# Cross-attention of a five-stage transformer block: four heads a step instead of two, written out

## The edit

`cross_attention` is written anew; the other stages are untouched (three conditions in the shared `LN` class now also take written-out group numbers).

- Four heads (two pairs) a step, four steps an entry. The scores fill four banks. The order on PE in a step `m`: scores; values of the step before; (step 1: half a projection;) keys of the next step's first pair; second keys; turn of the first half; a product of v (step 1: keys); (step 2: the next entry's context; some steps: two query products;) turn of the second half; a product of v (step 1: the other half of the projection).
- Keys, v, query and context products use the score banks once their exponentials are done, and one bank `PJ` which the projection shares. The keys are kept for two steps, probabilities for one; the split context is kept twice.
- The output projection is three passes of F32R: Wo2 is split in the setup, and the products with v leave PSUM as a high part (ACT) and a low part (DVE).
- The next group's query products are made in the last step of the third entry and in steps 0, 1, 3 of the fourth, a pair each.
- The residual addition goes from DVE to POOL; POOL splits two pairs' queries at once.
- Every loop of the stage is written out; no 17th context is loaded.
- Setup: token normalisation ahead of the weight subtractions, clears of weight tails on POOL ahead and its large clears behind the normalisation, fewer clears, the first query products in the setup, Wo2 loaded when its staging place is free.

PE's list in the loop. Before, one head pair (line 1026 ff.): transposes of probabilities, values, scores (B_k_hi, B_q_hi and so on), keys.

The diff, cut to PE's new loop and the pieces of the other lists that bear on it:

```diff
-        SB, TB, OB, YB, PJ = k.bank[0:2], k.bank[2:4], k.bank[4], k.bank[5], k.bank[6:8]
+        SB, TB = k.psum[:, 0:4, :], k.psum[:, 4:6, :]
+        BK = k.bank[0:4]
+        OB, PJ = k.bank[6], k.bank[7]
...
+            nc.gpsimd.memset(f32(wkl[CR:128, 1, :]), 0.0).then_inc(zeroed, 1)
+            nc.gpsimd.memset(f32(wvl[CR:128, 1, :]), 0.0).then_inc(zeroed, 1)
...
+            pool.wait_ge(ln.norm_done, GB)
+            nc.gpsimd.memset(PT[:, :, :].rearrange("p j n -> p (j n)"), 0.0).then_inc(init, 1)
...
+            def x_update(t):
+                pool.wait_ge(y_out, t + 2)
+                xt = k.x[:, t + 1:t + 2, :].rearrange("p a d -> p (a d)")
+                nc.gpsimd.tensor_tensor(xt, xt, tmp[:, :], ALU.add).then_inc(x_done, 1)
...
+            def exps(i, half):
+                act.wait_ge(max_done, 2 * i + half + 1)
+                for c in range(2 * half, 2 * half + 2):
+                    nc.scalar.activation(P[:, c, 0:S], SB[0:N, c, 0:S], ACT.Exp, bias=nm[:, c:c + 1],
+                                         accum_out=sm[:, c:c + 1]).then_inc(exp_done, 1)
+
+            def pt_evac(i):
+                act.wait_ge(t_done, 2 * i + 1)
+                nc.scalar.activation(PT[:, 0:2, :], TB[0:ST, :, 0:NS * N], ACT.Copy).then_inc(pt_act, 1)
...
+                        exps(i, 0)
+                        exps(i, 1)
+                        nk = not (end and m == 3)
+                        if nk:
+                            keys(2 * i + 2, par, 0, BK[0] if m == 1 else PJ)
+                        pt_evac(i)
+                        if nk:
+                            keys(2 * i + 3, par, 1, BK[1] if m == 1 else BK[0])
...
+                        if m == 2:
+                            act.wait_ge(y_done, t + 1)
+                            o_evac(t, 0)
+                            values_out(6 * t + 4, 1, 1, BK[1])
+                            if not end:
+                                cx.act_hi(nc, act, t + 1, (b + 1) % 2, (BK[2], BK[3]))
...
+            def project(half):
+                for u in range(4 * half, 4 * half + 4):
+                    nc.tensor.matmul(PJ[0:N, 0:D], oh[:, u, :], woh[:, u, :], start=(u == 0), stop=False)
+                    nc.tensor.matmul(PJ[0:N, 0:D], ol[:, u, :], woh[:, u, :], start=False, stop=False)
+                    ins = nc.tensor.matmul(PJ[0:N, 0:D], oh[:, u, :], wol[:, u, :], start=False, stop=(u == NP - 1))
...
+                        if m == 3:
+                            pe.wait_ge(v_out, 6 * t + 5)
+                            if not end:
+                                pe.wait_ge(cx.lo_done, 2 * (t + 2))
+                        scores(i, m)
...
+                        values(i - 1, (m - 1) % 4)
...
+                        if m == 1:
...
+                            project(0)
...
+                        if m != 1 and nk:
+                            keys(par, kc, ku, PJ)
+                        if nk:
+                            pe.wait_ge(exp_done, 4 * i + 1)
+                            keys(par, kc, ku + (m != 1), BK[0])
+                        turn(i, 0)
+                        if m == 1:
+                            keys(par, kc, ku + 1, BK[1])
+                        if m == 0:
+                            new_values(c, 0, 2, BK[1])
...
+                        if m == 2 and not end:
+                            pe.wait_ge(exp_done, 4 * i + 4)
+                            cx.pe_turn(nc, pe, k, t + 1, (BK[2], BK[3]))
...
+                                queries(2 * p, BK[2])
+                                queries(2 * p + 1, BK[3])
+                        turn(i, 1)
+                        if m != 1 and nk:
+                            pe.wait_ge(k_lo, 2 * i + 3)
+                        if m == 0:
+                            new_values(c, 1, 0, PJ)
+                        if m == 1:
+                            project(1)
```

More of the change, by code:

```diff
@@ L659, in sp_loop, with pe_turn @@
     def sp_loop(self, sp, c):
-        with sp.Fori(1, B) as t:
+        for t in range(1, B):
             sp.wait_ge(self.turned, t)
             self.load(sp, c, t)
[L664 to L669, removed]
+    def pe_turn(self, nc, pe, k, t, banks, first=False):
+        if first:
             pe.wait_ge(self.first_in, self.LOADS)
@@ L777, in _ @@
+            for g in range(NG):
+                group(g, g == NG - 1)
+            x_update(B - 1)
         @block.scalar
         def _(act):
-            cx.act_hi(nc, act, 0, k.bank[2:4])
+            cx.act_hi(nc, act, 0, 0, (BK[2], BK[3]))
             for i, (w, src) in enumerate(((wkh, 1), (wqh, 0), (wvh, 2))):
@@ new lines, in _, with group @@
+            values_out(0, 0, 0, BK[1])
+            values_out(1, 0, 1, PJ)
+            act.wait_ge(wo_in, 16)
+            nc.scalar.activation(woh[:, :, :], wo_raw, ACT.Copy).then_inc(wo_hi, 1)
+            def group(g, last):
+                for b in range(GB):
+                    t = g * GB + b
+                    end = last and b == 3
+                    for m in range(MT):
+                        i, par = MT * t + m, (m + 1) % 2
+                        exps(i, 0)
[7 more added lines that the diff above has]
+                        if m == 0:
@@ L840, in _ @@
-                        if u == NP - 1:
-                            for w in range(2):
-                                keys(t + 1, w, PJ[w])
-            for u in range(NP - LAG, NP):
-                pt_evac(B - 1, u)
+                            values_out(6 * t + 4, 1, 1, BK[1])
+                            if not end:
+                                cx.act_hi(nc, act, t + 1, (b + 1) % 2, (BK[2], BK[3]))
+                        if m == 3 and not end:
+                            values_out(6 * t + 6, 0, 0, BK[1])
@@ L845, in _ @@
+                        if m == 2:
+                            values_out(6 * t + 5, 1, 2, PJ)
+                        if m == 3 and not end:
+                            values_out(6 * t + 7, 0, 1, PJ)
+            for g in range(NG):
+                group(g, g == NG - 1)
             o_evac(B - 1, 1)
@@ L861, in _ @@
                                     ).then_inc(w_lo, 1)
-            for b in range(GB):
-                ln.dve_norm(nc, dve, 0, b, True)
             dve.wait_ge(w_hi, 2)
@@ L1052, in _ @@
-            for i in range(LAG + 1):
-                if i < LAG:
-                    turn(B - 1, NP - LAG + i)
-                values(B - 1, NP - LAG - 1 + i)
-            for part in range(4):
-                project(B - 1, part)
+            keys(0, 0, 0, PJ)
+            keys(0, 0, 1, BK[0])
+            pe.wait_ge(w_lo, 2)
+            pe.wait_ge(ln.lo_done, KT)
+            for p in range(MT):
+                if p >= 2:
+                    pe.wait_ge(q_act, p - 1)
+                queries(2 * p, (BK[2], TB[:, 0, :])[p % 2])
+                if p >= 2:
+                    pe.wait_ge(q_dve, p - 1)
+                queries(2 * p + 1, (BK[3], TB[:, 1, :])[p % 2])
@@ L1060, in feed_forward @@
+            for g in range(NG):
+                group(g, g == NG - 1)
+            values(MT * B - 1, 3)
+            pe.wait_ge(o_lo, 2 * B + 1)
+            project(0)
+            project(1)
 def feed_forward(nc, k, a, nxt, p, gated, load_out, wp_raw, wf_raw, wp_name, wf_name, cols, src, gain, shift):
```

544 lines of the change are left out of this document (285 added, 259 removed).

## The computation

```
q = (ln(x) @ Wq2) -> 16 heads of 64;  k, v = (context @ Wk2), (context @ Wv2) -> 16 heads of 64
attn = softmax(q k^T / 8);   x = (attn v) @ Wo2 + bo2 + x
```

## The kernel as it stood

| | us |
|---|---|
| median of 3 runs | 1627.85 (1627.73 to 1633.85) |
| profiled execution | 1631.89, of it the span of the trace 1630.0 |
| PE busy over the span | 1489.3 (91%) |
| DVE, ACT, POOL busy | 978.6, 911.2, 410.5 |
| cross-attention, from the first instruction of its setup to the last of its drain | 318.5 to 973.95 |

### Its profile

How to read it: one execution, slowest core, us unless ns; L and a number is a source line. 1 busy time by engine, 2 the same in 40 slices (tenths; PEclk the granted TensorE clock), 3 DMA queues, 4 the chain that set the end, 5 groups by cost and what they waited for, 6 DMA issues and landing times. The chain is left out here.

```text
span 1630.0 us, 36409 instructions
## 1 busy us (share of the span) xinstructions
PE 1489.3 (91%) x12230; PEld 1223.5 (75%) x12230; DVE 978.6 (60%) x2020; ACT 911.2 (56%) x2528; POOL 410.5 (25%) x679
## 2 busy tenths in 40 slices
PE   5999999789999999999999988896998989999687
PEld 4787877578887888788878867885777777777576
DVE  5547474766666667577666755446565656565443
ACT  3547363646555565565556644333576767676544
POOL 2011010241112111312031200003564656555100
PEclk9999999989999999999999998998899999999899
DMA  8000000020000000000000002000000000000000
GB/s 242 1 1 0 0 0 0 26 85 8 7 13 2 7 14 7 3 11 7 7 7 7 7 0 78 1 0 23 17 16 11 20 11 16 17 16 9 1 23 23
DMA packets 26176, 30.22 MB, mean 19 GB/s; under 512 B 1459, under 2 KB 24056, under 8 KB 25848
## 3 DMA queue, kind: packets, MB, share of 16 engines
q1 hardware_dynamic: 26104, 29.20, 6.1%
HBM read 27.36 MB, written 1.84 MB: 18 GB/s over the span
## 5 line engine op out<-in xcount | busy, mean ns | idle before, releaser
L795 ACT ACTIVATE B_probs<-banks,B_neg_max 112x375 f32<-112x375 f32 x256 | 145.4, 573 | 155.6 <-DVE B_neg_max L876 155.6
L876 DVE TENSOR_REDUCE B_neg_max<-banks 112x1 f32<-112x375 f32 x256 | 128.1, 542 | 93.9 <-PE banks L966 93.6
L1578 DVE TENSOR_REDUCE D_neg_max<-banks 112x2 f32<-112x750 f32 x128 | 114.1, 933 | 97.8 <-PE banks L1703 97.4
L1482 ACT ACTIVATE D_probs<-banks,D_neg_max 112x375 f32<-112x375 f32 x256 | 143.8, 574 | 51.6 <-DVE D_neg_max L1578 51.6
L769 POOL TENSOR_TENSOR B_q_hi<-B_q_group,ones 128x112 fp32r<-128x112 f32 x128 | 48.2, 377 | 341.8 <-PE banks L966 314.6
L632 PE MATMUL banks<-B_ctxT,B_wk_hi 128*128 128x378 f32 x390 | 123.0, 370 | 1.5 <-DVE B_wq_lo L865 1.5
L992 PE MATMUL banks<-B_probsT,B_v 126*64 126x112 f32 x1584 | 105.9, 269 | 0.0
L884 DVE TENSOR_SCALAR B_probs<-B_probs,B_rsums 112x375 f32<-112x375 f32 x258 | 100.9, 433 | 4.6
L976 PEld LDWEIGHTS banks<-ident,B_probs 112*126 112x126 f32 x786 | 87.0, 140 | 18.2 <-DVE B_probs L884 1.9
L337 ACT ACTIVATE A_probs<-banks,A_neg_max 112x112 f32<-112x112 f32 x256 | 87.2, 366 | 21.9 <-DVE A_neg_max L411 20.9
L1710 PE MATMUL banks<-ident,D_probs 112*126 112x112 f32 x780 | 99.1, 264 | 0.0
(11 more groups left out here) (324 smaller groups left out, 3937.4 us busy)
## 6 DMA issues: line engine op xcount, KB each, us to landing
ctx<-in_ctx_dram SPq DMA_DIRECT2D x35, 189.0 KB
ctx<-in_ctx_dram SPq DMA_DIRECT2D x35, 92.2 KB
w_stage<-in_L_xattn_Wq_dram SPq DMA_DIRECT2D x2, 1024.0 KB, 7.0
w_stage<-in_L_xattn_Wp_dram SPq DMA_DIRECT2D x1, 2048.0 KB, 7.9
w_stage<-in_L_xattn_W_dram SPq DMA_DIRECT2D x2, 1024.0 KB, 6.6
out_dram<-x_tokens SPq DMA_DIRECT2D x4, 448.0 KB, 3.2
x_tokens<-in_x_dram SPq DMA_DIRECT2D x1, 1344.0 KB, 17.5
w_stage<-in_L_xattn_Wk_dram SPq DMA_DIRECT2D x1, 1024.0 KB, 8.8
```

Source lines behind the costliest of these rows:

```text
L795: nc.scalar.activation(P[:, u % PS, j, 0:S], SB[j][0:N, 0:S], ACT.Exp, bias=nm[:, u % PS, j:j + 1], accum_out=sm[:, u % PS, j:j + 1]).then ...
L876: nc.vector.tensor_reduce(nm[:, u % PS, j:j + 1], SB[j][0:N, 0:S], AX.X, ALU.max, negate=True).then_inc(max_done, 1)
L1482: nc.scalar.activation(P[:, m % 2, j, 0:S], SB[0:N, j, 0:S], ACT.Exp, bias=nm[:, m % 2, j:j + 1], accum_out=sm[:, odd, 4 * m + j:4 * m + j ...
L1578: nc.vector.tensor_reduce(nm[:, m % 2, 2 * half:2 * half + 2], SB[0:N, 2 * half:2 * half + 2, 0:S], AX.X, ALU.max, negate=True).then_inc(m ...
```

## Measured

The edit saved 2.5% of the run time.

The changed kernel takes 1589.3 us (median of four runs, 1583.9 to 1591.4) against 1627.8 beside it: a ratio of 0.9745, 95% interval 0.9724 to 0.9766, so 38.5 us less. The forecast was 1591. The profiled execution is the shortest of the four, with a span of 1582.1 against 1630.0: 47.9 us less. Cross-attention, from its first transposes to its last residual, went from 655.45 us to 607.7.

What follows compares the result with a forecast made beforehand. The prediction took PE's instruction list to bound the cross-attention loop. Its terms, -36.8 - 9 - 6 - 3 - 6 - 2 + 26 = -37, took the 1627.85 us median to 1591, forecast band 1575 to 1606, range 1562 to 1622.

Steps and rivals of the forecast that it cites:

- fewer rounds: Cross-attention loop on PE: four rounds through three tilings instead of eight per entry, 0.53 us each; with context transposes, -36.8 us.
- queries spread: Query sections: products spread over four steps with other work between, so PE's waits for two banks go, -6 us.
- 17th entry, drain: Stage end: no keys, context or token turns for a next entry, -3 us; shorter projection after the last step, -2.
- setup: Before the first query product: normalisations clear of POOL's clears, weight-tail clears moved to POOL; -6 us, between -3 and -9.
- context wait: Third step of an entry: PE's next scores wait for DVE's context subtractions, 1.0 us, 15 times, +15.
- second step's copy: Second step of an entry: half a projection precedes the first keys and ACT's copy is 0.2 us late, +3.
- POOL beside scalings: POOL's rounding of the next group's tokens and the residual addition meet DVE's scalings, +5 us.
- Scores to values: Direct tiling change on PE: bounded between 0.09 and 0.29 us, lower end taken; the upper adds 13 over 64 steps.
- The second turn's margin: Each step's second transposes of probabilities: their inputs are ready at 5.85 us, PE asks at 6.1, leaving 0.25.
- the rival of thin margins: The second turn's 0.25 us slack vanishes; 0.3 to 0.4 wait in each of 64 steps, 1610 to 1617; chance 0.2.
- The rival of locked-out scalings: Each step's four DVE scalings blocked by POOL, 0.85 us per meeting; two per step give +51, 1642; chance 0.07.
- PE does not wait at all: Rival for the new loop order: all +26 us of new waits fall away, giving 1565; chance 0.17 of under 1575.

Runs made afterwards that it cites:

- the two profiles of the changed kernel: Traces of the changed kernel unmodified: the shortest of its first four runs (span 1582.1 us), and one from running it again, median 1592.0 us.
- combined version: Changed kernel with output weights' low part and token rounding behind scalings, context first in third step, half the last projection moved earlier: 1567.8 us, ratio 0.9627.

## Looking back

### Why the prediction was right, point by point

| term, us | forecast | measured | from |
|---|---|---|---|
| fewer rounds | -36.8 | -34.6 | plain entry 35.75 to 33.17 without its context wait, less 0.62 projection, plus 0.20 second step: 2.16 x 16 |
| projection | -9 | -9.9 | 0.62 x 16 |
| queries spread | -6 | -8 | a section's surplus over plain entries 12.8, now 10.2 without the late scalings, x 3 |
| first query section | none | -2.6 | first query product to first scores 15.1, now 12.5 (12.9 with the loops alone written out) |
| 17th entry, drain | -5 | -6.9 | last entry to last residual, over a plain entry: 12.25, now 5.4 |
| setup | -6 | -7.2 | 17.6, now 10.4 |
| context wait | +15 | +8 | 0.53 x 15 |
| second step's copy | +3 | +3 | 0.20 in starts x 16 |
| normalising ahead of maxima | +3 | 0 | steps with it last as long as those without |
| POOL beside scalings | +5 | +3.6 and +5.0 | 1.2 x 3; first step 13.3, now 8.3 |

The two rows on rounds and on queries are what is left of an entry's difference once the other rows are taken off. They add to -49.6; the stage's profile gives -47.8, and the rest is not taken apart. So for the stage the sum of -37 was 11 us too small, and its sign of being right, 618 us, was missed by 10 (607.7 in the first profile, 611.6 in the second). In the median the gain is 9 us less than in these two profiles. The other executions have no profile, but what varies between the traces lies outside the steps: the drain's clock (3.5 us), the clock of the first query section (2 us), and the later stage. That stage takes 382.6, 384.1, 384.8 and 387.9 us at a granted clock of 0.97, 0.96, 0.96 and 0.95 (combined version, before, the two profiles of the changed kernel), so its spread goes with the clock; what lowers it there stays open.

- *Rounds of tiling.* The mechanism stands: two changes more in a step bring 0.33 to 0.38 us back. Scores to values took the lower bound. The 0.53 a round is borne out by the sum alone; the 0.14 an entry that it gave less was not taken apart.
- *Setup.* Right; of its 7.2 us, 2.4 came back when the clears were put beside the normalisations, and the rest was not taken apart. Most of the 2.6 in the first query section is clock: in the profile before, its first 12 products ran at 1.2 GHz, 0.37 apart where 0.20 is usual.
- *Queries spread.* PE's waits there were 4.8 us in all before (0.34, 0.35 and 0.90, three times), and they are gone; the other 3 us were not taken apart.
- *Context wait.* The step that failed in size: "to 8.5; DVE follows with two context subtractions of 0.54, to 9.55". They ended at 9.04, since recorded lengths overlap on ACT. The cause and the place were right.
- *The second turn's margin* of 0.25 held in plain steps; the rival of thin margins does not appear.
- *The rival of locked-out scalings* was given 0.07 as a loss over all steps, and against it stood that POOL's query work ends before the scalings begin. That is so in plain steps. It came true at the places where POOL has long work: once with 4.54 us, three times with 4.4. The prediction had priced the second kind (+5) and overlooked the first: it followed the split of the output weights only as far as PE, "needs them in the second step, some 10 us on", and not to its neighbour on the port. The Trainium skill, SBUF — State Buffer, section "Who interferes with whom", has the first to issue hold the shared pair for its whole instruction, names `tensor_scalar` among the operations that can take both ports, and lets a VectorE instruction with at most one input in SBUF run beside GpSimd outside those two-port modes. The trace agrees: scalings and normalisations stretched, bank subtractions beside 4.60 us of POOL did not. By that rule the 4.54 us should have been a term.
- *PE does not wait at all* (1565) is near what the combined version comes to, 1568, with the waits taken away one by one and the drain filled.

So the mechanism was right and the median near the forecast by luck: waits of 19.6 instead of 26 and larger gains at the queries, setup and drain made the stage 11 us better than the sum, and about 9 us of clock and spread that no term held took most of it back.

### What to carry to other kernels

Where one engine's list is the time, count changes of tiling as instructions: here one costs 0.14 to 0.19 us, and putting four heads in a step instead of two gave 34.6 us against 19.6 of new waits. A long POOL instruction needs a place where DVE scales nothing; a wait on POOL that puts it behind the scalings gave back 5 us in its step and 4.3 in the loop. Build a chain of waits from starts, not from lengths laid end to end.

### What the runs showed of the hardware

- Consecutive ACT and DVE instructions overlap in the records by some 0.1 us: an exponential is recorded with 0.57 and the next instruction, which reads its sum, starts 0.46 later, a scaling has 0.41 and the next starts 0.33 later.
- DVE's scalings from SBUF to SBUF, 0.41 alone, are stretched to up to 3.5 us beside a POOL instruction of 4.54, while maxima and subtractions on the banks beside one of 4.60 keep 0.94 and 0.55.
- A drain with three waits of PE of 0.9 to 1.4 us fell to the lower clock in seven of eight traces (22.7 to 23.2 us, 19.7 in the eighth); with 1.4 us of products in place of the first wait it was shorter in both traces (19.3 and 20.3).
- One f32 projection product is recorded as two of 0.216 in starts; three in the rounded type take 0.354.
